# Modulation in column strips, one packed first load, and layer 0's query stack copies on ScalarE's DMA queue

**Profiler page.** The page is one execution under the profiler, slowest core; times in us unless marked ns, Lnnn a source line. Parts: engine busy times, 40 slices in busy tenths (PEclk is TensorE's granted clock), DMA queues, the critical chain, the costliest instruction groups (busy, mean ns, idle before and its releaser), DMA issues.

```text
span 250.1 us, 4632 instructions; the slowest of 8 cores (247.3 to 250.1 us)
## 1 busy us (share of the span) xinstructions
PE 223.4 (89%) x1724; PEld 144.2 (58%) x1724; DVE 158.4 (63%) x328; ACT 112.1 (45%) x230; POOL 66.3 (27%) x137
## 2 busy tenths in 40 slices
PE   8599977996899899998998988977999999787995
PEld 3356432553445554556645867855777776454894
DVE  7512689788888669555184662239859884878620
ACT  2016205546576556664555105501826875334341
POOL 8404231105019401002700040402215450252210
PEclk9959999999999999999999999999999999999999
DMA  7874696052222100592000000720342100000000
GB/s 171 178 280 129 176 222 173 1 207 92 105 87 72 44 16 0 140 276 95 1 0 3 0 0 0 195 59 11 160 129 95 78 4 6 0 3 0 0 25 21
DMA packets 10684, 20.34 MB, mean 81 GB/s; under 512 B 1493, under 2 KB 8101, under 8 KB 9893
## 3 DMA queue, kind: packets, MB, share of 16 engines
q1 hardware_dynamic: 10661, 20.04, 27.2%
HBM read 14.12 MB, written 0.26 MB: 58 GB/s over the span
## 4 chain that ended last, share of the span: by engine, by line
PE 55%; DVE 16%; issue 11%; POOL 6%; DMA 5%; ACT 3%; SPq 3%; POOLq 0%; DVEq 0%; ACTq 0%
PE R L1027 13%; PE A L1027 12%; PE PB L1027 12%; PE OA L1027 11%; DVE nmax L772 6%; DMA const<-in_const 4%; PE MI L1027 3%; SPq L449 3%; POOL rstd L557 2%; DMA qst<-qpart 2%; PE MI L1217 1%; DVE stat L688 1%; DVE feat L748 1%; POOL w L598 1%; DVE tok L703 1%
## 5 line engine op out<-in xcount | busy, mean ns | idle before, releaser
L772 DVE TENSOR_REDUCE nmax<-R 128x1 f32<-128x512 f32 (+1 forms) x96 | 61.5, 684 | 9.7 <-PE R L1027 9.3
L975 ACT ACTIVATE ring<-A 128x512 f32<-128x512 f32 x96 | 52.0, 593 | 23.9 <-PE A L1027 21.4
L1027 PE MATMUL R<-kst,qst 128*128 128x512 bf16 (+1 forms) x128 | 31.9, 329 | 5.1 <-DVE nmax L772 3.3
L1027 PE MATMUL A<-qst,kst 128*128 128x256 bf16 (+1 forms) x256 | 30.4, 247 | 0.4
L1027 PE MATMUL OA<-ring,vaug 128*32 128x256 f32 (+1 forms) x512 | 29.2, 333 | 0.4 <-ACT ring L975 0.4
L1027 PEld LDWEIGHTS A<-qst,kst 128*128 128x128 bf16 x256 | 18.6, 98 | 11.8 <-ACT ring L975 4.1
L1027 PEld LDWEIGHTS R<-kst,qst 128*128 128x128 bf16 (+1 forms) x128 | 10.8, 98 | 20.9 <-DVE nmax L772 12.0
L608 POOL TENSOR_SCALAR mpart<-nmax 128x8 bf16<-128x8 f32 x16 | 3.2, 198 | 67.5 <-DVE nmax L772 53.5
L1027 PEld LDWEIGHTS OA<-ring,vaug 128*32 128x32 f32 x512 | 12.7, 108 | 8.8 <-issue 5.9
L1021 ACT ACTIVATE wide<-PB,cols 128x256 f32<-128x256 f32 (+1 forms) x16 | 6.7, 421 | 17.5 <-PE PB L1027 17.2
L1009 ACT ACTIVATE wide<-wide 128x512 f32<-128x512 f32 x12 | 7.6, 630 | 12.8 <-DVE wide L877 12.8
(11 more groups left out here) (188 smaller groups left out, 397.0 us busy)
## 6 DMA issues: line engine op xcount, KB each, us to landing
w<-in_w SPq DMA_DIRECT2D x4, 1024.0 KB, 6.7
kst<-kpart SPq DMA_DIRECT2D x24, 128.0 KB, 2.4
qst<-qpart SPq DMA_DIRECT2D x18, 128.0 KB, 2.6
ada_b<-in_ada_b SPq DMA_DIRECT2D x2, 1024.0 KB, 9.3
w_pqc<-in_pqc SPq DMA_DIRECT2D x2, 768.0 KB, 7.0
rowv<-in_rowv SPq DMA_DIRECT2D x2, 640.0 KB, 7.9
ada_a<-in_ada_a SPq DMA_DIRECT2D x2, 512.0 KB, 3.6
w_qk<-in_qk SPq DMA_DIRECT2D x2, 512.0 KB, 7.3
```

What stands on the lines that cost most here:

```text
L772: e.tensor_reduce(to, r, AX.X, ALU.max, negate=True).then_inc(s_max, 1)
L975: e.activation(ring[:, m % RING, :], A[:, m % 2, :], ACT.Exp).then_inc(exp_done, 1)
L1027: return e.matmul(o, l, r, start=start, stop=stop, skip_group_check=True)
```

**Starting point.**

| | us |
|---|---|
| median of 3 runs | 253.2 (252.21 to 268.3) |
| profiled execution, its own time | 251.86 |
| its span, slowest core (6) | 250.1 (cores 247.3 to 250.1) |
| PE busy | 223.4 (89%) |
| DVE busy | 158.4 (63%) |
| ACT busy | 112.1 (45%) |
| POOL busy | 66.3 (27%) |
| chain that ended last | PE 55%, DVE 16%, issue 11%, POOL 6%, DMA 5% |

**Reference program.**

```python
for layer in (0, 1):
    mod = silu(cond) @ W_mod + b_mod                  # 256 -> 6 * 256
    shift_a, scale_a, gate_a, shift_m, scale_m, gate_m = split(mod, 6)
    xn = ln(x) * (1 + scale_a) + shift_a
    q, k, v = split_heads(xn @ W_qkv + b_qkv)
    x = x + gate_a * (softmax(q @ k.T / 4) @ v @ W_proj + b_proj)
    qc = ln(x) @ W_q + b_q
    kc, vc = split(context @ W_kv + b_kv)             # 64 context rows
    x = x + softmax(mask(qc @ kc.T / 4)) @ vc @ W_c + b_c
    xm = ln(x) * (1 + scale_m) + shift_m
    x = x + gate_m * (gelu(xm @ W_1 + b_1) @ W_2 + b_2)
```

**Patch.**

- The packed first load: `ada_a0` (weights of mod_a), the conditioning columns with the bias columns, and the identity come in one DMA instead of three. x is laid out so that each half is one contiguous run per partition. The gate biases no longer come as a load of their own; `ada_b` carries its biases, and grows from 1,024 to 1,152 KB.
- Modulation by strips: `silu_c`, broadcast to 32 columns, is the stationary side; four strips of the weights' columns go to four groups of 32 PSUM partitions. DVE copies the result, PE transposes it, and spreads the gates over the partitions with one-column selections of the identity.
- The six query stack copies of each of layer 0's halves are issued by ScalarE on its own DMA queue, between its evacuations; the key copies and all of layer 1's stay on SyncE.
- Each engine has its own list of steps, and the orders differ from the common one in places.

```diff
+        first = sb("first", [P, KC * 2 * D + KC + L * NCOL + P + HC])
+        ada_b = sb("ada_b", [P, (4 * KC + 1) * D])
+        modrow = sb("modrow", [P, D])
...
# SyncE, the start of its list (before: mod_a 0, x 0, x 1, cols, gates 0, const, qk 0, rows 0, v 0, ones, mod_b 0,
#   k_parts 0, q_parts 0, k_parts 1, kv 0, q_parts 1, max_row 0, context 0, mod_a 1, max_row 1, max_row 2,
#   pqc 0, w2 0, max_row 3, rows 1)
+load mod_a 0, load x 0, load x 1, load rows 0, load qk 0, load ones 0, load mod_b 0, load v 0, k_parts 0, k_parts 1, load context 0, max_row 0, load kv 0, load rows 1, load mod_a 1, load w2 0, max_row 1, max_row 2,
...
# ScalarE
+turn1 0, turn1 1, k 0, q 0, q_parts 0, k 1, q 1, q_parts 1, max_row 0, scores 0 0, ...
...
# TensorE (before: k 0, q 0, k 1, prep 1, q 1, v 0, rows 0 0)
+13, warm 14, turn1 0, warm 15, warm 16, warm 17, warm 18, prep 0, turn1 1, warm 19, warm 20, k 0, warm 21,
+warm 22, q 0, warm 23, warm 24, k 1, warm 25, warm 26, warm 27, warm 28, mod_row 1, warm 29, q 1, v 0, prep 1,
+rows 0 0, rows 0 1, ...
...
         # ScalarE's program
+                elif step == "q_parts":
+                    stack_side(e, "q", qst, qpart, Q_TERMS, q_high, q_part, i[0])
...
         # VectorE's program
+            def mod_row(k):
+                n = MODS.index(k)
+                e.wait_ge(mod_full, n + 1)
+                if PREP[k][0] == "mod_a":
+                    ins = e.tensor_copy(modrow[:, 0:P], PB[:, 0, 0:P])
+                else:
+                    ins = e.tensor_tensor(modrow, PB[:, 0, 0:D], ada_b[:, 4 * KC * D:], ALU.add)
+                ins.then_inc(mod_ready, 1)
...
         # TensorE's program: def mod_row(k), then def prep(k)
+                n = w.shape[2] // STRIPS
+                for q in range(KC):
+                    for j in range(STRIPS):
+                        ins = mm(PB[j * STRIP:(j + 1) * STRIP, 0, 0:n], silu_c[:, q:q + 1].broadcast_to([P, STRIP]),
+                                 w[:, q, j * n:(j + 1) * n], q == 0, q == KC - 1)
+                ins.then_inc(mod_full, 1)
...
+                    for c in range(1 if what == "mod_a" else KC):
+                        ins = e.transpose(PB[:, 0, D + c * P:D + (c + 1) * P], modrow[:, c * P:(c + 1) * P], ident)
                     if what == "mod_b":
-                        for q in range(KC):
-                            ins = mm(PB[:, 1, :], silu_c[:, q:q + 1].broadcast_to([P, P]), w[:, q, 2 * D:], q == 0, q == KC - 1)
+                        for j in range(2):
+                            ins = mm(PB[:, 1, j * D:(j + 1) * D], ident[:, j * STRIP:j * STRIP + 1].broadcast_to([P, P]), modrow)
...
                     # mod_a and mod_b, shift and scale
-                    for j in range(2 * KC):
-                        for q in range(KC):
-                            ins = mm(PB[:, 0, j:j + 1], w[:, q, j * P:(j + 1) * P], silu_c[:, q:q + 1], q == 0, q == KC - 1)
```

More of the change, by code:

```diff
@@ L56 @@
 RING = 8
[L59 removed]
+COLS = dict(shift_a=KC, scale_a=KC, q=KC, k=KC, cq=KC, ck=KC, b1=MC)
 COL, _n = {}, 0
@@ L145 @@
 PREP_P = PREP.index(("mod_b", 1))
[L162 to L201, removed]
@@ L207 @@
-"""
-def order():
-    steps = [step.split() for step in STEPS.split(",")]
-    return [tuple(int(w) if w.isdigit() else w for w in step) for step in steps]
-ORDER = order()
+MODS = [k for k, (what, _) in enumerate(PREP) if what in ("mod_a", "mod_b")]
+STRIPS = 4
+STRIP = P // STRIPS
+SYNC_STEPS = """
+load mod_a 0, load x 0, load x 1, load rows 0, load qk 0, load ones 0, load mod_b 0, load v 0, k_parts 0, k_parts 1, load context 0, max_row 0, load kv 0, load rows 1, load mod_a 1, load w2 0, max_row 1, max_row 2,
@@ new lines @@
+max_row 3, load pqc 0, load qk 1, max_row 4, max_row 5, load v 1, load kv 1, max_row 6, load w1 0, load mod_b 1,
+max_row 7, k_parts 2, q_parts 2, max_row 8, load pqc 1, max_row 9, k_parts 3, max_row 10, load w2 1, max_row 11,
+max_row 12, max_row 13, max_row 14, load w1 1, max_row 15, fc2 2 0 3, fc2 3 0 3
+"""
+POOL_STEPS = """
+stat1 0, stat1 1, q_parts 0, q_parts 1, rows 0 3, rows 1 3, rows 2 3, rows 3 3, prep 4, rows 4 3, rows 5 3, fold_b 0,
+fold_p 0, add_p 0, fold2 0 0, rows 6 3, proj 0, norm2 0, rows 7 3, fold2 0 1, add_p 1, cross_proj 0, fold2 0 2, proj 1,
@@ new lines @@
+norm2 1, norm3 0, fold2 0 3, cross_proj 1, stat1 2, q_parts 2, norm3 1, rows 8 3, stat1 3, rows 9 3, rows 10 3,
+rows 11 3, fold_p 1, fold_b 1, rows 12 3, rows 13 3, rows 14 3, fold2 1 0, factors 12, fold2 1 1, add_p 2, rows 15 3,
+factors 13, factors 14, add_p 3, proj 2, norm2 2, factors 15, proj 3, norm2 3, fold2 1 2, cross_proj 2, norm3 2,
+fold2 1 3, cross_proj 3, norm3 3
+"""
+VECTOR_STEPS = """
+zero_q 0, stat1 0, norm1 0, stat1 1, mod_row 0, prep 0, norm1 1, turn1 0, turn1 1, k_parts 0, ident 0, mod_row 1,
@@ new lines @@
+k_parts 1, v 0, rows 0 0, rows 0 1, rows 0 2, rows 0 3, prep 1, v 1, rows 1 0, rows 1 1, rows 1 2, rows 1 3, rows 2 0,
+rows 2 1, rows 2 2, rows 2 3, rows 3 0, prep 2, rows 3 1, mod_row 3, rows 3 2, rows 3 3, prep 3, turn_u 0, rows 4 0,
+prep 4, rows 4 1, rows 4 2, turn_u 1, rows 4 3, rows 5 0, rows 5 1, rows 5 2, rows 5 3, turn_u 2, rows 6 0, rows 6 1,
+turn_u 3, rows 6 2, rows 6 3, proj 0, rows 7 0, norm2 0, rows 7 1, rows 7 2, turn_u 4, cross_rows 0 0 0,
+cross_rows 0 0 1, rows 7 3, cross_rows 0 1 0, cross_rows 0 1 1, cross_turn 0 0 1, cross_turn 0 1 1, cross_norm 0 0,
@@ new lines @@
+cross_norm 0 1, turn_u 5, cross_proj 0, turn_u 6, turn_u 7, norm3 0, turn3 0, proj 1, norm2 1, cross_rows 1 0 0,
+cross_rows 1 0 1, cross_rows 1 1 0, cross_rows 1 1 1, cross_turn 1 0 1, cross_turn 1 1 1, cross_norm 1 0,
+cross_norm 1 1, cross_proj 1, norm3 1, fc2 0 0 3, fc2 0 1 3, turn3 1, stat1 2, norm1 2, turn1 2, k_parts 2, fc2 1 0 3,
+rows 8 0, rows 8 1, fc2 1 1 3, rows 8 2, rows 8 3, stat1 3, rows 9 0, v 2, rows 9 1, norm1 3, rows 9 2, turn1 3,
+rows 9 3, rows 10 0, rows 10 1, rows 10 2, rows 10 3, k_parts 3, v 3, rows 11 0, rows 11 1, mod_row 5, rows 11 2,
@@ new lines @@
+rows 11 3, prep 5, rows 12 0, turn_u 8, rows 12 1, rows 12 2, rows 12 3, rows 13 0, rows 13 1, turn_u 9, factors 12,
+rows 13 2, rows 13 3, rows 14 0, turn_u 10, factors 13, rows 14 1, rows 14 2, rows 14 3, rows 15 0, factors 14,
+turn_u 11, rows 15 1, rows 15 2, rows 15 3, turn_u 12, prep 6, turn_u 13, factors 15, proj 2, norm2 2, turn_u 14,
+turn_u 15, cross_rows 2 0 0, cross_rows 2 0 1, proj 3, cross_turn 2 0 1, norm2 3, cross_norm 2 0, cross_norm 2 1,
+cross_rows 3 0 0, cross_rows 3 0 1, cross_proj 2, norm3 2, cross_turn 3 0 1, turn3 2, cross_norm 3 0, cross_norm 3 1,
@@ new lines @@
+cross_proj 3, norm3 3, turn3 3, fc2 2 0 3, fc2 3 0 3
+"""
+SCALAR_STEPS = """
+turn1 0, turn1 1, k 0, q 0, q_parts 0, k 1, q 1, q_parts 1, max_row 0, scores 0 0, scores 0 1, scores 0 2, max_row 1, scores 0 3, scores 1 0,
+take_u 0, scores 1 1, max_row 2, scores 1 2, scores 1 3, scores 2 0, max_row 3, take_u 1, scores 2 1, scores 2 2,
+scores 2 3, scores 3 0, take_u 2, max_row 4, scores 3 1, scores 3 2, scores 3 3, scores 4 0, take_u 3, scores 4 1,
+max_row 5, scores 4 2, turn_o 0, scores 4 3, scores 5 0, scores 5 1, max_row 6, take_u 4, turn2 0, scores 5 2,
@@ new lines @@
+cross_q 0, cross_rows 0 0 0, scores 5 3, scores 6 0, scores 6 1, cross_rows 0 0 1, cross_rows 0 1 0, max_row 7,
+scores 6 2, cross_turn 0 0 0, cross_rows 0 1 1, take_u 5, cross_turn 0 1 0, scores 6 3, scores 7 0, scores 7 1,
+scores 7 2, take_u 6, scores 7 3, take_u 7, turn_o 1, fc1 0 0, fc1 0 1, fc1 0 2, fc1 0 3, turn2 1, cross_q 1, fc1 0 4,
+cross_rows 1 0 0, fc1 0 5, cross_rows 1 0 1, cross_rows 1 1 0, cross_turn 1 0 0, cross_rows 1 1 1, cross_turn 1 1 0,
+fc1 0 6, fc1 0 7, fc1 1 0, fc1 1 1, fc1 1 2, turn1 2, fc1 1 3, k 2, fc1 1 4, q 2, fc1 1 5, fc1 1 6, fc1 1 7, max_row 8,
@@ new lines @@
+turn1 3, scores 8 0, k 3, max_row 9, scores 8 1, take_u 8, scores 9 0, max_row 10, scores 9 1, scores 10 0, max_row 11,
+take_u 9, scores 10 1, scores 11 0, take_u 10, max_row 12, factors 12, scores 11 1, take_u 11, max_row 13, factors 13,
+scores 12 0, scores 12 1, scores 13 0, max_row 14, take_u 12, scores 13 1, take_u 13, max_row 15, scores 14 0,
+scores 14 1, turn_o 2, factors 14, scores 15 0, take_u 14, scores 15 1, turn2 2, take_u 15, factors 15, cross_q 2,
+turn_o 3, cross_rows 2 0 0, cross_rows 2 0 1, cross_turn 2 0 0, turn2 3, cross_q 3, cross_rows 3 0 0, cross_turn 3 0 0,
@@ new lines @@
+cross_rows 3 0 1, fc1 2 0, fc1 2 1, fc1 2 2, fc1 2 3, fc1 2 4, fc1 2 5, fc1 2 6, fc1 2 7, fc1 3 0, fc1 3 1, fc1 3 2,
+fc1 3 3, fc1 3 4, fc1 3 5, fc1 3 6, fc1 3 7
+"""
+TENSOR_STEPS = """
+warm 0, warm 1, warm 2, warm 3, warm 4, warm 5, warm 6, warm 7, mod_row 0, warm 8, warm 9, warm 10, warm 11, warm 12,
+warm 13, warm 14, turn1 0, warm 15, warm 16, warm 17, warm 18, prep 0, turn1 1, warm 19, warm 20, k 0, warm 21,
+warm 22, q 0, warm 23, warm 24, k 1, warm 25, warm 26, warm 27, warm 28, mod_row 1, warm 29, q 1, v 0, prep 1,
@@ new lines @@
```

(99 more changed lines are left out.)

75 lines of the change are left out of this document (35 added, 40 removed).

**After the run.** Run time went down by 4.1%.

| | before | after |
|---|---|---|
| median, us | 253.83 (4 runs) | 242.93 (242.2 to 243.78, 4 runs) |
| ratio of the times | | 0.9592 (95% interval 0.9524 to 0.966) |
| profiled execution, own time; span | 251.86; 250.1 | 242.2; 240.3 |
| PE / DVE / ACT / POOL busy, us | 223.4 / 158.4 / 112.1 / 66.3 | 215.0 / 157.0 / 114.0 / 67.7 |

What follows compares the result with a forecast made beforehand. It took the opening's chain of loads, PE and stack copies, and later mostly PE, to bound the kernel. Gains of 2.8 us there and 1.5 later sum to 4.3: 253.2 - 4.3 = 248.9 us, range 246.2 to 252.4.

Steps and rivals of the forecast that it cites:

- The opening: First 31 us, loads, PE work and stack copies up to DVE's row-maxima reductions: 2.8 us of gain should reach the first rows.
- an earlier identity: In the opening, first transposes wait for the identity until 12.25 us; the packed load, issued first, removes that wait.
- a wait for the projection weights: Before the k projection, 640 KB of rows precede these weights and x needs normalising, so the earlier start gains 1.3 us.
- 1.3 us less for mod_b: In the opening, overlapping strips replace mod_b's 1.84 + 1.96 us on PE, saving about 1.3 us.
- the serial issue: SyncE issues first query copies (4.85 us), then second key copies (3.84); two queues overlap them, ending PE's wait until 30.24 us.
- The modulation: Strips shorten PE's work: about 1.3 us at mod_b, 1 in each of layer 1's two, 1.5 of those 2 counting.
- the sum: Whole kernel: 2.8 us from the opening and 1.5 from later modulations, 4.3 us in all.
- The way to the other side: 2.7 MB of SyncE loads delay second row maxima; PE stands, losing 2 to 3 us: 252 us (within 2%: 0.57).

**Why the prediction was right in the opening and wrong in the whole.**

It forecast 248.9 us, 246.2 to 252.4, and the time is 242.93: the direction was right, the gain was more than twice as large, and the range missed.

**The opening: right in size, half right in reason.** It forecast 2.8 us to the first reduction of row maxima, from an earlier identity, a wait for the projection weights, and 1.3 us less for mod_b. Measured are 2.7 on the median of the eight cores (30.6 to 27.9 us), though they spread from 26.4 to 29.6 after, and the slowest core gained 1.2. The weights did end the wait for the k projection (PE stood 1.76 us for them on one core). But it also said that query copies on a second DMA queue would end the serial issue that held the first rows back. With these copies put back on SyncE the first reduction came at 28.0 us on the median core, 0.1 later. The trace before had said as much: PE's weight load stood only 0.51 us for a query copy there. The kernel with the copies put back took 244.92 us, 2.0 more than the change, with intervals that overlap; the median core lost 1.2 of them past the opening, scattered and unexplained. The modulation seems to have carried more of the opening than the prediction gave it: with its old products put back the opening ended at 30.4 us, 2.5 later, though part of that is their place and a half clock on three cores. The packed load was not taken out by itself, so its own share isn't shown.

**The modulation: right in mechanism, too small in what reaches the end.** It counted some 1.3 us for the first mod_b and about 1 for each of layer 1's two, of which 1.5 to reach the end. The four modulations took 11.5 us of PE before and take 6.8 now, 4.7 less, where the estimates for three of them came to 3.3. With the old products put back alone the kernel took 249.04 us, 6.1 more than the change, part of it a fallen clock and part the place at which they then stood. With the old order behind the opening, and all else of the change kept, the median core was 1.8 us faster past it than the kernel before (215.0 to 213.2), close to the 1.5 us forecast; a shorter wait for the context is in that too. So its worth depends on the order around it.

**The step that failed: the sum had no term for the orders.** The prediction read the new lists of steps only for what they put in danger, and took all that follows DVE's first reduction of row maxima (past the opening) as it was but for the modulation: 1.5 us. There the median core gained 7.4 (215.0 to 207.6). With the old order of all engines put back from PE's first scores for the row maxima on, and all else kept, the kernel took 247.63 us and the median core 5.6 us more past the opening. That is the main cause of the outcome: the new order of steps past the opening carries 4.7 of the 10.3 us (5.1 by the ratios, 0.9795 against 0.9592). Without it the kernel lies inside the forecast range. The diff had these lists in plain sight; the stage from the first to the second residual of layer 0, which has nothing else new in it, went from 35.1 to 33.7 us on the median core of every kernel with the new order, and the tail, from layer 1's first residual to the end, from 37.5 to 36.7 or 36.8. In the tail the reason is read from the rows: ScalarE now makes the copy for the last output projection of self-attention ahead of an exponential (6.9 us into the tail and not 7.9), and the second residual of layer 1 comes 0.8 us earlier. For the other stages it isn't worked out which steps of which engine it was.

**The way to the other side: it came, and cost next to nothing, here.** It said that 2.7 MB of loads ahead of the 6 KB copy of the second row maxima would make PE stand and lose 2 to 3 us. In the change that copy took 4.57 us to land on the slowest core, and PE stood 0.6 us for it there and on the other seven not at all. In the old kernel with the new orders behind the opening, where 256 KB of gates stand in that queue as well, it did come true: 6.31 us to land and 2.36 of waiting on one core, then a lower clock to beyond 60 us, and 252.51 us in all, hardly a gain. With those loads set behind the copy the same kernel took 250.48.

**What follows from the whole.** Neither half shortened the launch alone: orders without the other parts gave 255.18 us, the other parts without the new orders 256.25, both slower than before (ratios 1.009 and 1.010), in part through stalls that my splitting made (6.1 us for the conditioning columns in the one, 4.5 us for a DVE copy in the other). The launch takes as long as its slowest core, and there lies a part of this: with the orders alone, two cores whose clock stayed up took 211.5 and 211.0 us past the opening, some 4 less than the median core before (215.0), while the four on which PE stood 2.0 to 2.9 us for the copy fell below full clock and took 214.9 to 217.5. The parts' gains don't add, and a share for each of them isn't settled. Nor is why the clock stays up in the changed kernel in layer 1, where the new orders in the old kernel, with the loads behind the copy, lost it on all cores; that run was on a chip where the kernel before also had a lower mean clock (0.973 against 0.984).

**What to carry to other kernels.**

When a diff replaces the order in which engines take their steps, give the order a term of its own: go through the stages that nothing else touches, and ask which engine has what ahead of the piece others wait for. A small copy that releases PE belongs ahead of large loads on its queue. Where PE consumes what another engine makes from PE's own output, put other PE steps in between, or PE stands (4.5 us here). Where the clock of PE falls after a wait, the stall costs more than its length: a core that stood 2.36 us for a copy took 55.6 us for the first attention, and one that didn't 49.2. Such a fall may be why two changes together gain more than their sum; these runs don't prove it. And ask of a shorter piece of work what waits for it: GpSimd's saved fold was on the chain that the page traces, and gained nothing.
